# Eight slots in place of four in the ring of gathered rows of a relational graph layer

**Trace summary.** One profiled execution on the slowest core, in us unless ns is written; L12 is line 12 of the kernel. 1 busy time (PEld: TensorE's weight loads), 2 busy tenths in 40 slices (PEclk: granted clock), 3 DMA queues, 4 the chain that ended last, 5 costly groups with the idle time before them and its releaser, 6 DMA issues. The chain is left out here.

```text
span 7186.8 us, 83910 instructions
## 1 busy us (share of the span) xinstructions
PE 4353.8 (61%) x18940; PEld 2307.0 (32%) x18941; DVE 4000.0 (56%) x6280; ACT 1871.7 (26%) x2810; POOL 2289.1 (32%) x2170
## 2 busy tenths in 40 slices
PE   4888476133997165389756677566676444440387
PEld 2454375111443032174323333223332112220123
DVE  7987376698997599454322333222333122227898
ACT  1475111013885322244201111001111001110254
POOL 0000000500000065210266666566665666650000
PEclk8999687666998588699877889767887666665798
DMA  1471664434664277405555566555665444443444
GB/s 34 155 237 42 217 252 175 144 116 131 181 180 133 95 274 261 156 29 197 186 158 176 183 200 203 167 168 178 191 205 186 139 134 132 137 127 114 133 135 118
DMA packets 465578, 1145.77 MB, mean 159 GB/s; under 512 B 63211, under 2 KB 254210, under 8 KB 452828
## 3 DMA queue, kind: packets, MB, share of 16 engines
q1 hardware_dynamic: 293672, 550.53, 23.7%
q0 software_dynamic: 134816, 447.33, 21.0%
q10 hardware_dynamic: 36996, 146.80, 5.6%
HBM read 886.09 MB, written 261.55 MB: 160 GB/s over the span
## 5 line engine op out<-in xcount | busy, mean ns | idle before, releaser
L2682 POOL DMA_INDIRECT rel2s_rows<-rel_table,rel2s_at x640 | 617.3, 965 | 391.7 <-issue 222.2
L2682 POOL DMA_INDIRECT rel1s_rows<-rel_table,rel1s_at x640 | 626.1, 978 | 359.9 <-issue 277.4
L2682 POOL DMA_INDIRECT rel0s_rows<-rel_table,rel0s_at x640 | 626.2, 978 | 341.7 <-issue 282.1
L2884 PE MATMUL rel2s_acc<-rel2s_rows,rel2s_hot 128*128 x732 | 397.2, 553 | 491.4 <-issue 280.4
L2126 POOL TENSOR_TENSOR mamb_st<-mam_u,mamb_bc 128x1600 f32<-128x1600 f32 x64 | 230.9, 3608 | 1138.0 <-DMA mamb_bc<-dbc 1138.0
L1677 PE MATMUL gatx_acc<-gatx_w,gatx_feat 128*65 128x400 f32 x1600 | 541.5, 501 | 24.8 <-DVE gatx_w L1569 24.8
L2884 PE MATMUL rel1s_acc<-rel1s_rows,rel1s_hot 128*128 x732 | 319.6, 456 | 247.2 <-issue 173.5
L2884 PE MATMUL rel0s_acc<-rel0s_rows,rel0s_hot 128*128 x732 | 315.7, 451 | 240.9 <-issue 186.8
L1569 DVE SCALAR_TENSOR_TENSOR gatx_w<-gatx_w,gatx_adj 128x1600 f32<-128x1600 f32 x200 | 363.9, 1820 | 0.5 <-ACT gatx_w L1625 0.5
L1416 DVE CUSTOM_DVE_ANT_0 gatm_junk<-gatm_srow,gatm_gone 128x3200 bf16<-128x3200 f32 x100 | 343.5, 3489 | 33.5 <-DMA gatm_srow<-gat_scores 29.2
L1677 PE MATMUL latx_acc<-latx_w,latx_feat 128*65 128x400 f32 x800 | 291.7, 509 | 101.1 <-DVE latx_w L1569 101.1
(11 more groups left out here) (612 smaller groups left out, 9384.8 us busy)
## 6 DMA issues: line engine op xcount, KB each, us to landing
mamb_bc<-dbc SPq DMA_DIRECT2D x128, 800.0 KB, 5.8
agg_strip<-strips SPq DMA_DIRECT2D x100, 800.0 KB, 5.7
gatx_adj<-adj SPq DMA_DIRECT2D x200, 400.0 KB, 3.0
adj<-adj_counts SPq DMA_DIRECT2D x25, 1600.0 KB, 7.1
latx_adj<-adj SPq DMA_DIRECT2D x100, 400.0 KB, 3.1
rel_table<-rel0p_prod POOLq DMA_DIRECT2D x25, 1536.0 KB, 6.3
rel_table<-rel0s_prod ACTq DMA_DIRECT2D x25, 1536.0 KB
rel_table<-rel1s_prod ACTq DMA_DIRECT2D x25, 1536.0 KB
```

Of the source, the lines that this page charges most:

```text
L2682: pool.indirect_dma_start(rows[k][:, u, :], None, table, bass.IndirectOffsetOnAxis(ap=at[:, n:n + 1], axis=0)).then_inc(s_in[u], 16)
L2884: one = nc.tensor.matmul(acc[a][:, :], hots[k], most_two[k], start=fresh and k == 0, stop=False)
```

**Timings so far.**

| what | us |
|---|---|
| time, median of 3 runs (lowest, highest) | 7211.5 (7202.43, 7221.27) |
| the profiled execution's own time | 7188.47 |
| its span in the profile | 7186.8 |
| GpSimd busy with gathers in layer 0, 1, 2 (640 each) | 626.2, 626.1, 617.3 |
| TensorE busy in the whole span | 4353.8 (61%) |
| VectorE busy in the whole span | 4000.0 (56%) |

**Task.**

```python
def _rgcn_layer(x, W, root, bias, src, dst, seg):        # seg = edge_type * N_NODES + dst
    agg = jax.ops.segment_sum(x[src], seg, num_segments=N_REL * N_NODES)
    agg = agg.reshape(N_REL, N_NODES, -1)
    return jnp.einsum('rnd,rde->ne', agg, W) + x @ root + bias
for l in range(N_LAYERS - 1):                            # N_LAYERS = 3, N_REL = 8
    h = jax.nn.relu(_rgcn_layer(h, weights[l], roots[l], biases[l], src, dst, seg))
h = jax.nn.sigmoid(_rgcn_layer(h, weights[-1], roots[-1], biases[-1], src, dst, seg))
```

**Patch.** The constant SLOTS goes from 4 to 8. The rings of rows, numbers and one-hots and the number of DMA semaphores of a layer follow it, as do the unrolled bodies of GpSimd's and SyncE's loops and the rounding of the number of groups (to a multiple of SLOTS; a layer has 160). The pool of DMA semaphores grows with it.

```diff
-SLOTS = 4
+SLOTS = 8
...
-        g.pool_sems = [ctx.enter_context(nc.semaphore(f"pool_dma{n}")) for n in range(36)]
+        g.pool_sems = [ctx.enter_context(nc.semaphore(f"pool_dma{n}")) for n in range(48)]
```

**After the run.** New time over old: 1.0087, so slower.

With eight slots the kernel takes 7270.18 us, median of four runs (7263.14 to 7277.47), against 7207.1 us (7202.43 to 7221.27) for four runs of the kernel before: a ratio of 1.0087, with a 95% interval of 1.0073 to 1.0102. It is 63 us slower where 120 us of gain were forecast. The profiled execution has a span of 7271.2 us against 7186.8. The profiled execution of the kernel before was the quickest on record (7188.47 us), so the traces differ by 84 us where the medians differ by 63.

The account below looks back on a forecast made before the run. GpSimd's issuing of gathers was taken to bound the three relational layers. Of 245 us of slot waits freed, about half would return at evictions, leaving 120 us gained: 7211.5 - 120 = 7090 us, range 6980 to 7195.

Parts of the forecast that it names:

- GpSimd's issuing sets the pace: In the three relational layers, 640 gathers at 1.25 us need about 800 us of 952; only GpSimd's waits between can go.
- The waits for a free slot: GpSimd's gaps with the list written but no ring slot free, about 245 us, should nearly vanish with eight slots.
- About half of that comes back: About half of the 245 us freed returns as longer index-list waits at VectorE's evictions, leaving 120 us gained.
- The work is the same: The 160 groups are already a multiple of eight, so no padding groups are added.
- Strongest way to the other side: More gathers in flight lengthen landings; evictions in 72 tiles come 0.7 us later than the ring saves: about 7260 us; slower 0.08.

**Why the prediction was wrong.**

The kernel became 63 us slower (7270.18 against 7207.1 us) where the forecast was 7090 us and faster. Point by point:

- *GpSimd's issuing sets the pace of the three relational layers, 1.25 us a gather, 800 us of a layer of 952.* The price of a gather held (946 ns after, 949 before), and with pauses put in after every eighth gather a layer came within 10 us of GpSimd's own sum. With the change, though, GpSimd stood about 190 us in each of the first two layers, up from 150.
- *The waits for a free slot, about 245 us, go with eight slots.* They mostly went: counted from the instruction records of the three layers, 230 us before and 68 us after, 162 us saved.
- *About half of that comes back as waits at VectorE's eviction, where VectorE writes the next index list only after it has evicted the tile before.* This step failed, and with it the sum. More than all of it came back: the waits for the list grew by 245 us, from 183 to 428, against the 162 us saved. The half had no row behind it, and it went wrong in two ways. In the last layer, where TensorE kept its pace, 30 us were saved and 36 us came back, so the deeper ring gained nothing there (970.2 us before, 971.2 after). In the first two layers the ring also slowed TensorE, which the forecast took for unchanged: 132 us were saved there and 209 us came back. Of the waits for the list in the second layer, those right behind an eviction were 29 us in 8 of 24 tiles before, and 120 us in 22 of 24 tiles after.
- *The work is the same.* It was: 160 groups, the same instructions on TensorE, VectorE and ScalarE.
- *Strongest way to the other side: landings get longer, 7260 us.* The time was close by luck, the mechanism was another. From the start of a group's last gather to SyncE's count of its landing the median in the second layer is 3.1 us before and after.

The main cause of the measured outcome is that the lead given to GpSimd slows TensorE in the first two of the three layers. With seven groups of lead GpSimd issues there up to 36 gathers without standing still, in place of 24; late in those rows the matmuls with which TensorE adds up a group of gathered rows (a visit) follow one another in steps of 1.4 to 3.5 us in place of about 0.2. In the first two layers the idle time ahead of the second matmul of each pair in a visit, where there is nothing to wait for, rose from 17 to 235 us. These tiles end later, VectorE evicts them later, and GpSimd, whose index lists VectorE writes after the eviction, stands longer for the list (120 us behind the evictions of 22 tiles in the second layer, in place of 29 us behind 8). The layer takes 36 us more in each of the first two layers, after the waits that the ring did save. Four runs bear on it; the kernel before took 7227.97 us on the chip of the first and the last, and 7225.63 us on that of the other two. With the lead alone set back to three groups, and everything else of the change kept, that idle time was 42.5 us and the time 7212.48 us, 0.998 of the kernel before. With the lead kept and GpSimd held for 2.8 us after every sixteenth gather it was 102 us, and the time 7242.85 us, 1.003 of the kernel before, less than the 1.009 of the change alone although GpSimd had 320 us more to do. Held after every eighth, it was 26 us, and each layer took about what GpSimd's own work and the pauses add up to, 7379.25 us in all. With the one-hots' lead set back in place of GpSimd's it was 172 us, and the time 7281.05 us, 1.008 of the kernel before: the loss was all there, so it does not follow that idle time one for one.

The third layer did not lose (970.2 to 971.2 us). Its idle time ahead of the second matmuls of the pairs is only 9.9 us after, although GpSimd issues up to 44 gathers there without standing still: past the 24th gather of such a row 10 of 167 steps of TensorE took over 0.65 us, against 112 of 112 in the first two layers. So a long row alone does not slow TensorE; something that the first two layers have and the third has not must come with it. What that is was not tested; the first two layers also multiply each tile into the next layer's table and write it to HBM (the queue with these writes moved 47 MB in each of them while the gathers ran, and 5 MB in the third).

What in the chip makes the steps slow is open. It is not the bytes: with a third of them in each gather the idle time was 286 us and the time 7299.66 us (1.010 of the kernel before). It is not the granted clock: that costs 0.2 us a matmul, and the steps lost up to 2.9 us. A long row of gathers goes with it, but is not enough, as the third layer shows; and in the first two, 16 to 23 gathers into a row, 7 of 384 steps were slow in the kernel before and 200 of 451 with the change. The section "Instruction fetch mechanics" of the page "Runtime: NRT & Kernel Launch" of the Trainium skill says that a taken branch out of the pages at hand forces a fetch by DMA. The trace doesn't bear that out as the cause: the two queues that the page of the profile marks as instruction carried 41 and 53 packets in the whole execution before and 41 and 54 after, far fewer than there are slow steps. None of them lies between 4782.8 and 5529.3 us of the kernel after, where the slow stretch from 4988 to 5013 us is, and TensorE's instructions are the same in both kernels.

**What to carry to other kernels.**

A producer's waits are not pure slack: before a ring is deepened to remove them, ask what the consumer does at the moment when they fall, and what else an uninterrupted producer takes from the chip. Where GpSimd gathers with indirect DMAs beside a TensorE that works in short matmuls, cap its lead by a count that can be set apart from the number of slots, and measure a short lead beside the long one: here three groups of lead took 0.998 of the time before, and seven took 1.009. And a deeper ring is worth little while one engine writes the producer's orders in program order behind an eviction: the lead is spent at each tile's end. In the third layer, where nothing slowed TensorE, the ring saved 30 us of waits for a slot and lost 36 us to waits for the list.

**What the runs showed of the hardware that was not expected.**

- While GpSimd issued indirect DMAs in a long unbroken row (1.25 us a gather), matmuls of the first two layers that wait for nothing started in steps of mostly 1.4, 2.1 or 2.8 us, multiples of about 0.7 us. All 112 steps that came after the 24th gather of a row were slow there, and 10 of 167 in the third layer. Some register instructions of VectorE and SyncE took about 0.7 us too, where their median is about 0.06 us or less. On VectorE they are no cost by themselves: with GpSimd's lead at three groups there were more of them than in the kernel before (126 and 133 of 0.6 to 0.8 us in the first two layers against 49 and 49), and the time was that of the kernel before.
- The effect does not shrink with the bytes (286 us of idle time ahead of the second matmuls of the pairs with 512-byte rows, 235 us with 1536-byte rows), and a stand of 2.8 us after every eighth gather nearly ends it, one of 0.8 us does not.
- An iota of 128x800 in the simple pattern took 0.81 us and one of 128x3200 took 2.8 us; elsewhere in the kernel an iota of 128x800 in a pattern of another form took 2.1 us.
